# Attention value products in blocks of four units every second turn, with six weight buffers

**Profile.** How to read it: one execution, slowest core, us unless ns; L and a number is a source line. 1 busy time by engine, 2 the same in 40 slices (tenths; PEclk the granted TensorE clock), 3 DMA queues, 4 the chain that set the end, 5 groups by cost and what they waited for, 6 DMA issues and landing times.

```text
span 881.5 us, 16478 instructions
## 1 busy us (share of the span) xinstructions
PE 744.4 (84%) x6104; PEld 432.5 (49%) x6104; DVE 613.5 (70%) x1428; ACT 420.4 (48%) x582; POOL 163.4 (19%) x158
## 2 busy tenths in 40 slices
PE   2667885798999999999999999999999841999992
PEld 1643662445455544644554545454544331566661
DVE  4667477687888888697787796787793242376675
ACT  2111103602676666666566656566657810455550
POOL 4203402310000000202013202022211313023333
PEclk9787997855999999999999999899999955999997
DMA  4011401543066311221222320321000202312200
GB/s 138 1 48 53 138 0 30 174 131 50 2 122 111 63 24 32 52 36 18 51 42 61 51 48 7 50 55 47 2 3 2 74 0 78 90 32 73 67 20 24
DMA packets 21898, 46.30 MB, mean 53 GB/s; under 512 B 5545, under 2 KB 14684, under 8 KB 19776
## 3 DMA queue, kind: packets, MB, share of 16 engines
q1 hardware_dynamic: 18912, 37.94, 19.0%
q0 software_dynamic: 2656, 6.31, 2.1%
q10 hardware_dynamic: 256, 1.05, 0.4%
HBM read 28.62 MB, written 15.95 MB: 51 GB/s over the span
## 4 chain that ended last, share of the span: by engine, by line
PE 67%; DVE 19%; issue 6%; ACT 3%; POOL 2%; DMA 1%; SPq 1%; POOLq 0%; DVEq 0%; ACTq 0%
PE ps L763 14%; PE ps L833 13%; PE ps L992 7%; PE ps L806 7%; DVE mx L1363 6%; PE ps L636 6%; PE ps L710 4%; DVE mxb L1363 4%; PE ps L1011 3%; PE ps L773 3%; PE ps L880 2%; PE ps L813 2%; DVE hc L1321 2%; PE ps L669 1%; PE ps L896 1%
## 5 line engine op out<-in xcount | busy, mean ns | idle before, releaser
L1144 ACT ACTIVATE pT<-ps 128x1024 f32<-128x1024 f32 (+1 forms) x320 | 283.0, 938 | 145.0 <-PE ps L813 101.4
L1363 DVE TENSOR_REDUCE mx<-ps 128x1 f32<-128x512 f32 (+2 forms) x448 | 266.2, 647 | 76.8 <-PE ps L763 44.9
L763 PE MATMUL ps<-ks,qs 64*128 64x512 f32 (+3 forms) x768 | 215.1, 444 | 21.6 <-DVE mx L1363 14.5
L763 PEld LDWEIGHTS ps<-ks,qs 64*128 64x128 f32 x768 | 101.7, 196 | 161.0 <-DVE mx L1363 103.2
L833 PE MATMUL ps<-pT,vs 128*32 128x512 f32 (+3 forms) x1536 | 160.5, 506 | 0.2 <-ACT oT L1100 0.2
L806 PE MATMUL ps<-qs,ks 64*128 64x512 f32 (+3 forms) x768 | 125.4, 391 | 5.0 <-ACT turned_c L1125 1.7
L1363 DVE TENSOR_REDUCE mxb<-ps 128x2 f32<-128x256 f32 (+2 forms) x192 | 106.8, 598 | 15.6 <-PE ps L773 11.2
L806 PEld LDWEIGHTS ps<-qs,ks 64*128 64x128 f32 x768 | 69.5, 191 | 17.5 <-ACT pT L1144 9.2
L1694 POOL COPY vs<-v_all 128x288 f32<-128x288 f32 x16 | 7.3, 462 | 361.3 <-PE ps L833 361.2
L992 PE MATMUL ps<-w_exp,hT_t 128*128 x140 | 67.6, 606 | 1.5 <-ACT hT_t L1183 1.5
L773 PE MATMUL ps<-eye_b,mask_k 64*128 64x64 bf16 (+1 forms) x768 | 68.8, 210 | 0.0
(11 more groups left out here) (206 smaller groups left out, 816.1 us busy)
## 6 DMA issues: line engine op xcount, KB each, us to landing
qs<-q_parts SPq DMA_DIRECT2D x60, 128.0 KB
ks<-k_parts SPq DMA_DIRECT2D x120, 64.0 KB
h_row<-h_sorted SPq DMA_DIRECT2D x35, 128.5 KB, 2.1
q_parts<-part SPq DMA_DIRECT2D x8, 512.0 KB
k_parts<-part SPq DMA_DIRECT2D x8, 512.0 KB
xt<-in_L_attn_x_dram SPq DMA_DIRECT2D x4, 512.0 KB, 4.5
w_exp<-in_L_ffn_expert_wv_dram SPq DMA_DIRECT2D x4, 512.0 KB, 8.7
w_exp<-n_L_ffn_expert_proj_dram SPq DMA_DIRECT2D x4, 256.0 KB, 9.5
```

Of the source, the lines that this page charges most:

```text
L763: last = mm(ps[:, ring_bank(n, 2 * k + r), a * nk:(a + 1) * nk], qs[g][rows(h, KZ), h // 2, t * P:(t + 1) * P], ks[g][rows(h, KZ), h // 2, ...
L1144: A(pT[k % 4][:, 0:w].rearrange("p (r q) -> p r q", r=2), ps[:, pair:pair + 2, 0:w // 2], ACT.Exp, scale=SCALE).then_inc(s_ex, 1)
L1363: V.tensor_reduce(to[:, heads[0] % 2, at:at + m, col], ps[:, ring_bank(n, idx), 0:m * nk].rearrange("p (h k) -> p h k", h=m), AX_X, ALU.ma ...
```

**Old kernel.**

| what | before |
| --- | --- |
| median of three runs | 883.93 us |
| profiled execution, its own time | 883.53 us |
| its span | 881.5 us |
| granted TensorE clock, mean | 0.904 |
| TensorE busy (matmuls) | 744.4 us, 84% |
| VectorE busy | 613.5 us, 70% |
| ScalarE busy | 420.4 us, 48% |
| value products (L833), busy | 160.5 us |
| exponentials (L1144), busy | 283.0 us |
| reductions of maxima (L1363, two groups), busy | 266.2 + 106.8 us |
| chain that ended last | PE 67%, DVE 19% |

**Computes.**

```python
x = _layernorm(x + state_space_mixer(x))
# _attn: layer norm, causal convolution of width 3, q, k, v with rotary tables
scores = jnp.einsum('bqhd,bkhd->bhqk', q, k) / jnp.sqrt(jnp.float32(D))
scores = jnp.where(causal, scores, jnp.float32(-1e+30))
p = jax.nn.softmax(scores, axis=-1)
y = jnp.einsum('bhqk,bkhd->bqhd', p, v).reshape(B, T, C)
x = x + y @ proj_w
x = x + _moe(x, ...)        # best of four experts for each token
x = _layernorm(x)
```

**Change tried.** The value products of two turns are put together: turns 1, 3, 7 and 9 have four units, turns 4 and 5 two, and turns 0, 2, 6 and 8 none. The weight buffers go from four to six, and ScalarE's wait for a free buffer goes with them.

```diff
+WEIGHTS = 6
...
+        pT += [rb(f"pT{n}", [P, T]) for n in range(4, WEIGHTS)]
...
-        MR_CREDIT, EX_CREDIT, PV_CREDIT, OC_CREDIT, OT_CREDIT = 2, 2, 4, 1, 2
+        MR_CREDIT, EX_CREDIT, PV_CREDIT, OC_CREDIT, OT_CREDIT = 2, 2, WEIGHTS, 1, 2
...
-                                  vs[par][:, j, h, :], pT[u % 4][:, at:at + nq],
+                                  vs[par][:, j, h, :], pT[(NEU * n + u) % WEIGHTS][:, at:at + nq],
...
+            WEIGHED = {1: range(10, 14), 3: range(14, 18), 4: range(18, 20), 5: range(0, 2), 7: range(2, 6), 9: range(6, 10)}
...
-                    for k in (2 * i - 2, 2 * i - 1):
-                        if k < TAILU:
-                            if tail:
-                                weigh(lo, lo_g % 2, HEAD + k)
-                        else:
-                            weigh(hi, hi_g % 2, k - TAILU)
+                    for k in WEIGHED.get(i, ()):
+                        if i > TAILU // 2:
+                            weigh(hi, hi_g % 2, k)
+                        elif tail:
+                            weigh(lo, lo_g % 2, k)
...
-                act.wait_ge(s_pv, NEU * n + k - 3 + PV_CREDIT)
+                act.wait_ge(s_pv, NEU * n + k + 1 - WEIGHTS + PV_CREDIT)
...
-                A(pT[k % 4][:, 0:w].rearrange("p (r q) -> p r q", r=2), ps[:, pair:pair + 2, 0:w // 2],
+                A(pT[(NEU * n + k) % WEIGHTS][:, 0:w].rearrange("p (r q) -> p r q", r=2), ps[:, pair:pair + 2, 0:w // 2],
```

**Forecast.** The prediction took TensorE as almost always busy in attention, VectorE following closely. A net loss of 1.1 us a step over 15 steps, 16 us, less 1 us won, taken as 13 us, gave 897 us, range 881 to 909.

**Outcome.** New time over old: 1.0422, so slower.

The changed kernel takes 921.77 us (median of four runs, 916.02 to 922.47) against 883.72 us for the kernel before in the same session: 1.0422 times as long, 95% interval 1.0377 to 1.0466. That is 38 us slower, where 13 us slower had been forecast. The profiled execution took 916.02 us, with a span of 914.0 us, so the trace shows 32.5 of the 38 us.

What follows compares the result with a forecast made beforehand.

Steps and rivals of the forecast that it cites:

- VectorE loses its time to catch up: Attention turns 0, 2, 6 and 8: without value blocks TensorE waits for reductions; net loss about 1.1 us a step.
- turns 8 and 9: Unit-by-unit walk from 467.24: both turns took 5.57 us before, doubled block ends about 6.3 us in; net 0.7 us lost.
- a value block has a fixed cost of 0.16 us: Value blocks on TensorE: 0.21 us per 128 columns and 0.16 us fixed; about 64 fewer blocks save some 10 us.
- the sum over the other turns: Per step, estimated: 0.4 us lost in turns 6 and 7, 0.2 in 0 and 1, 0.15 won in 2 and 3.
- The rounding from some 15 down to 13 us: Whole-kernel loss: 16 us over 15 steps less 1 us won, taken as 13 us because the smaller pairs are rough.
- the last two steps win 1 us: Last two steps, said to have no maxima: 1 us won, subtracted from the 16 us loss.
- The two more buffers as neutral: Weight buffers in attention: two more only keep ScalarE as free as before; no time assigned.
- The strongest way to the other side: VectorE's lag absorbed, TensorE never waits longer, 64 x 0.16 us saved whole, 874 us; faster by over 0.5% given 0.16.

**Why the prediction had the direction right and the size wrong.**

The main cause of the measured outcome: in the turns without value products TensorE meets a ring of three PSUM banks that VectorE has not emptied yet, and waits at VectorE's pace; then a doubled block of 1.85 us leaves VectorE idle. The value products of each turn had covered part of the reductions. At full clock a step without routing work (the choice of experts) beside it lost 1.91 us; with reductions over half the columns in both kernels it lost 1.39, and with reductions over an eighth and exponentials over a quarter 0.40 (whole kernel: 38, 20.6 and 4.8 us). With exponentials over a quarter alone the loss stayed as it was (919.3 us, 1.043 times the kernel before; the changed kernel itself 921.8, 1.042 times). That TensorE waits in the ring is read from the traces; no run changed the number of its banks or took the transposes out of it.

- That the change is slower because VectorE loses its time to catch up: right, as those runs show. For turns 8 and 9 the forecast walked through unit by unit; it said a net 0.7 us lost and measured is 0.60, with the four waits where they were expected.
- That a value block has a fixed cost of 0.16 us: right. Where TensorE waited for nothing (turns 2 and 3, with reductions over an eighth and exponentials over a quarter of their columns in both kernels) joining two blocks saved 5.34 - 5.18 = 0.16 us. The Trainium skill, "TensorEngine Tiling (Array Packing)", section "Key Properties", says that changing the tiling mode drains TensorE; the trace agrees as far as it goes: in the block at 291.86 the matmuls of four column tiles start 0.43 us after the four before them, and the first one in row tiles of 64 starts 0.54 us after the last four, so that 0.11 of the 0.16 us stand at that change.
- The step that failed is the sum over the other turns: "by the same reckoning I estimate 0.4 lost in turns 6 and 7, 0.2 in 0 and 1, and 0.15 won in 2 and 3". Measured are 0.60 and 0.37 lost, and in 2 and 3 not 0.15 won but 0.34 lost, so that a step loses 1.91 us and not 1.1. Turns 2 and 3 had been taken for safe because the output's transpose gives them more TensorE work. But that transpose takes a place in the same ring, so each unit behind it needs a later reduction: by the trace, one unit started 0.60 us behind its partner for that. The line of the program that puts the transposes into the list of places was there to read. In steps 2 to 15 the waits came to about 23 us, where the sum had 16 us for 15 steps.
- The rounding from some 15 down to 13 us, because the smaller pairs were rough, went the wrong way: the rough ones were all too small.
- That the last two steps win 1 us: wrong. The step without maxima lost 2.27 us (25.79 to 28.06), at mean granted clocks of 0.93 and 0.94. There ScalarE plays VectorE's part: with exponentials over a quarter of their columns that step took 24.87 us in the changed kernel and 24.57 in the kernel before, both at 0.93, so the loss there fell to 0.30. The last step, up to its last transposes, took 10.42 us before and 12.34 after; some 1.6 of these 1.9 us fall to one doubled block that took 3.42 us at a granted clock of 0.53, where such a block takes 1.85 at full clock.
- The two more buffers as neutral: right, 883.0 against 881.1 us with the buffers alone.
- The strongest way to the other side, that TensorE would not wait longer and 10 us would be saved: even with reductions over an eighth and exponentials over a quarter of their columns, the changed kernel ended 4.8 us behind the kernel before with the same.

Of the 38 us the traces hold 32.5, 26.6 of them in steps 2 to 15. Seven of these steps ran at full clock in both traces and lost 1.5 to 2.1 us each, 13.2 together. In five the clock of the changed kernel fell to about 1.2 GHz for a short stretch, each time across a joined block; they lost 16.6, of which some 7.1 are the clock's if the rest is taken as 1.9 a step. In the other two it was the kernel before whose clock fell, and they gained 3.2. With the old order and six buffers (879.8 us in the traced run) these two took 33.9 us each at full clock, where the kernel before took 35.2 and 36.4 and the changed kernel 34.2: the clock had cost the kernel before 3.8. So the waits make about 23 of the 26.6 us, and the clock, net, about 3.4. Why the other runs of the changed kernel are up to 6 us longer than the traced one stays open: their mean granted clock, 0.903 to 0.905, was no lower than its 0.900, and their clock in each step was not seen.

The Trainium skill, "Perfetto Trace Analysis", section "Optimization Strategy", says that a gap that repeats on the engine that should be saturated can mean that SBUF or PSUM buffers ran out. The trace agrees: idle times of 0.41 to 0.55 us ahead of weight loads, ended by reductions, stand at the same places of turns 8 and 9 in step 2 as in step 3, and it is three banks that ran out.

**What to carry to other kernels.**

In this kernel, work on TensorE that needs no slot of a ring is what hid the engines that empty the rings; gathering it into larger blocks left one stretch without cover and one in which those engines idled. Before joining blocks, walk through the ring for each stretch that loses its cover, with every user of a place in it, transposes too, and compare the slots' release times with TensorE's work: a saving of 0.16 us for each joined block cost 0.5 to 0.76 us of waits here. If one pair of turns has been walked through and the others guessed, the guess is the part to distrust.

**What had not been expected of the hardware.**

The kernel before was held by VectorE far more than its rows said. In a step TensorE counted as busy for 27.77 of 28.16 us; with short reductions and exponentials the same TensorE work took 24.87 us. Of the difference of 3.3 us, 2.9 had counted as busy, so waits stood in what the modelled ends of matmuls make look like work; and 48 us of the whole kernel went with reductions over half their columns alone.

A doubled block can run at a lower clock. Busy times and granted clock of the changed kernel, for a block in step 3, a block in step 4, and 6 us that end 1.9 us ahead of the second:

```profile
268.05:269.90 1.85, 1.85 (x17) 0.42 (x16) 0.79 (x2) 1.13 (x3) 0.00 (x0) 1.00 0.00 0
...
321.93:325.47 3.54, 3.54 (x18) 0.60 (x16) 1.88 (x6) 1.02 (x2) 0.00 (x0) 0.52 0.02 5
314.00:320.00 6.00, 5.73 (x52) 3.20 (x52) 4.42 (x9) 4.32 (x6) 0.00 (x0) 1.00 0.18 27
```

The same block took 1.85 us at 2.4 GHz and 3.54 us at 0.52 of that, near 1.2 GHz, after 6 us at full clock in which TensorE was busy for 5.73; the 1.9 us between were at full clock too. In the trace of the changed kernel each of the five such stretches in steps 2 to 15 covers all or part of a joined block; in the kernel before the two cover scores and single blocks alike. It is not the doubled block as such: with reductions over an eighth and exponentials over a quarter of their columns, the changed kernel has doubled blocks in each step and kept the full clock in 14 of the 15 steps from 2 to 16. Why it fell here is not shown.
